# Column-group sums of V, a projection tile moved by a step, SyncE's order and one output buffer in an attention-plus-experts kernel

**Trace summary.** The page is one execution under the profiler, slowest core; times in us unless marked ns, Lnnn a source line. Parts: engine busy times, 40 slices in busy tenths (PEclk is TensorE's granted clock), DMA queues, the critical chain, the costliest instruction groups (busy, mean ns, idle before and its releaser), DMA issues.

```text
span 2412.5 us, 54870 instructions
## 1 busy us (share of the span) xinstructions
PE 2281.1 (95%) x19764; PEld 2014.2 (83%) x19764; DVE 1608.2 (67%) x4247; ACT 1500.4 (62%) x4302; POOL 1576.8 (65%) x1885
## 2 busy tenths in 40 slices
PE   5999999999999999999999999978999999999998
PEld 4888878888888888888887888857889898989897
DVE  3777767777777767777777787775555555555543
ACT  2677767777777767777776776773444444444442
POOL 6566765676666766676677666626767666666663
PEclk8999999999999999999999999988999999999999
DMA  5545665665575575576566557447656565656561
GB/s 158 121 122 119 188 153 125 162 169 131 140 207 120 126 210 123 123 189 154 123 161 174 131 139 198 109 127 252 221 193 216 177 226 180 210 180 212 184 209 54
DMA packets 359119, 393.05 MB, mean 163 GB/s; under 512 B 170686, under 2 KB 236350, under 8 KB 356800
## 3 DMA queue, kind: packets, MB, share of 16 engines
q1 hardware_dynamic: 336832, 339.30, 51.4%
q0 software_dynamic: 22016, 50.24, 6.2%
HBM read 196.50 MB, written 105.01 MB: 125 GB/s over the span
## 4 chain that ended last, share of the span: by engine, by line
PE 73%; ACT 7%; SPq 5%; DVE 5%; POOL 4%; issue 3%; DMA 3%; POOLq 0%; ACTq 0%; DVEq 0%
PE p_proj L314 14%; PE p_score L541 9%; PE p_turn L541 9%; PE p_turn L400 8%; PE p_proj L563 7%; PE p_proj L324 6%; PE p_score L386 5%; PE p_att L417 4%; ACT prob L660 4%; SPq L1364 4%; PE p_att L563 4%; PE p_misc L366 2%; DVE prob L915 2%; PE p_misc L514 2%; PE p_misc L437 1%
## 5 line engine op out<-in xcount | busy, mean ns | idle before, releaser
L915 DVE CUSTOM_DVE_ANT_0 prob<-p_score,mask 128x384 f32<-128x384 f32 x768 | 581.1, 831 | 193.4 <-PE p_score L386 186.1
L660 ACT ACTIVATE prob<-prob,neg_max 128x384 f32<-128x384 f32 (+1 forms) x1024 | 595.1, 582 | 16.6
L400 PE MATMUL p_turn<-ident,prob 128*128 128x128 f32 x2816 | 440.9, 280 | 34.5 <-ACT prob L660 34.5
L400 PEld LDWEIGHTS p_turn<-ident,prob 128*128 128x128 f32 x2816 | 335.2, 143 | 77.1 <-ACT prob L660 43.5
L314 PE MATMUL p_proj<-xt,wt 128*128 128x256 f32 x3072 | 387.7, 282 | 8.7 <-DVE xt L833 5.7
L314 PEld LDWEIGHTS p_proj<-xt,wt 128*128 128x128 f32 x3072 | 380.0, 190 | 14.7 <-issue 13.5
L674 ACT ACTIVATE probT<-p_turn 128x512 f32<-128x512 f32 x448 | 262.7, 587 | 150.4 <-PE p_turn L400 150.4
L386 PE MATMUL p_score<-ks,qn 96*128 96x384 f32 (+1 forms) x1024 | 310.4, 379 | 35.7 <-DMA ks<-ks 23.4
L1189 POOL CAST stage<-stage 128x256 fp32r<-128x256 f32 x256 | 101.6, 397 | 365.6 <-ACT stage L629 365.1
L1202 POOL CAST qn<-q_land 96x1024 fp32r<-96x1024 f32 x128 | 258.4, 2021 | 0.0
L541 PE MATMUL p_score<-xe,wsplit 128*128 128x320 f32 x1536 | 253.9, 315 | 3.7 <-DVE hid L1032 2.3
(11 more groups left out here) (136 smaller groups left out, 4075.2 us busy)
## 6 DMA issues: line engine op xcount, KB each, us to landing
q_land<-stage SPq DMA_DIRECT2D x512, 64.0 KB, 2.0
ks<-stage SPq DMA_DIRECT2D x512, 64.0 KB, 2.1
wraw<-in_L_ffn_w_gate SPq DMA_DIRECT2D x32, 1024.0 KB, 5.7
wraw<-in_L_ffn_w_up SPq DMA_DIRECT2D x32, 1024.0 KB, 6.7
wraw<-in_L_ffn_w_down SPq DMA_DIRECT2D x32, 1024.0 KB, 5.1
res<-in_L_attn_x SPq DMA_DIRECT2D x64, 256.0 KB, 3.1
sum_rows<-res SPq DMA_DIRECT2D x64, 256.0 KB, 3.1
xn_rows<-xn SPq DMA_DIRECT2D x64, 256.0 KB, 3.1
```

The costliest lines, as they stand in the source:

```text
L400: m = e.transpose(p_turn[:, n % 2, g * P:(g + 1) * P], prob[:, (s * QH + g) % SR, jj * P:(jj + 1) * P], ident[:])
L660: a = e.activation(prob[:, slot, 0:wd], prob[:, slot, 0:wd], ACT.Exp, bias=neg_max[:, par, T, g:g + 1], scale=SCALE, accum_out=row_sum[:, ...
L915: e.tensor_tensor_reduce(prob[:, slot, 0:CH * wd].rearrange("p (t c) -> p c t", c=CH), p_score[:, g % 2, 0:CH * wd].rearrange("p (c t) -> ...
```

**Timings so far.**

| what | us |
|---|---|
| time, median of 3 runs (2411.95 to 2412.8) | 2412.61 |
| time of the profiled execution | 2414.24 |
| span of the profiled execution | 2412.5 |
| busy TensorE matmuls | 2281.1 (95%) |
| busy TensorE weight loads | 2014.2 (83%) |
| busy VectorE | 1608.2 (67%) |
| busy ScalarE | 1500.4 (62%) |
| busy GpSimd | 1576.8 (65%) |
| TensorE's wait for ScalarE's exponentials (L400 for L660), 36 times | 34.5 |
| TensorE's wait for K's doubled part (L386), 5 times | 23.4 |
| median time of a doubling copy from issue to landing | 4.3 |

**Reference program.**

```python
xn = layernorm(x)
q = (xn @ Wq.T + bq).reshape(b, 16, 1024, 32)          # k, v alike
mask = (j >= i - 128) & (j < i + 128)
scores = where(mask, q @ k.T, 0.0) * 32 ** -0.5        # outside the band: score 0, not -inf
att = softmax(scores) @ v                              # so every row of v counts
# experts: 32 of them, top-1, capacity ceil(1.25 * 8192 / 32) = 320 rows each
y = (silu(g) * u) @ w_down[e]                          # g, u = buf @ w_gate[e], buf @ w_up[e]
out = x + att + (xn + where(accepted, y * gate, 0.0))
```

**Change tried.** V's tile sums are made by four matmuls of 32 columns for each tile instead of one of 128. The last of K's four projection tiles goes from step 3 to step 4 on TensorE, ScalarE and GpSimd, and with it the copies of K's second half, from step 3 to step 4, and K's doubling, from step 5 to step 6, on SyncE. SyncE takes the late row's load at the end of a step instead of ahead of the copies of q and k. The second copy of the output rows (`base_rows`) is gone: the experts gather from `out_rows`.

```diff
@@ TensorE, far_sums
                 for t in range(NT):
-                    m = e.matmul(p_misc[:, 2 * t:2 * t + 2], vn[:, q % 2, t, :], ones2[:], start=True, stop=True)
+                    for g in range(QH):
+                        cols_g = slice(g * D, (g + 1) * D)
+                        m = e.matmul(p_misc[cols_g, 2 * t:2 * t + 2], vn[:, q % 2, t, cols_g], ones2[:],
+                                     start=True, stop=True, skip_group_check=True)
                 m.then_inc(s_vsum, 1)
@@ TensorE, chunk
-                if T < 4:
+                if T < 3:
                     project(q + 1, T // 2, 2 * (T % 2) + n)
+                elif T in (3, 4) and n == 0:
+                    project(q + 1, 1, T - 1)
                 elif T in (5, 6) and n == 0:
                     project_v(q + 1, T - 5)
@@ ScalarE, step
                 if T < 4 and ahead:
                     stage_out(q + 1, T // 2, 2 * (T % 2))
+                if T == 4 and ahead:
+                    stage_out(q + 1, 1, 3)
...
-                if T < 4 and ahead:
+                if T < 3 and ahead:
                     stage_out(q + 1, T // 2, 2 * (T % 2) + 1)
@@ GpSimd, step
-                if ahead and T < 4:
+                if ahead and T < 3:
                     for f in range(2 * (T % 2), 2 * (T % 2) + 2):
                         stage_split(q + 1, T // 2, f)
+                if ahead and T in (3, 4):
+                    stage_split(q + 1, 1, T - 1)
@@ GpSimd, gather_base
-                        out=yb[0:wd, x_ % 2, r, :], out_offset=None, in_=base_rows[:, :],
+                        out=yb[0:wd, x_ % 2, r, :], out_offset=None, in_=out_rows[:, :],
@@ SyncE, late_store (and the waits for s_base on GpSimd)
                 e.dma_start(out_rows[tt * P:(tt + 1) * P, :], ao[:, t, :]).then_inc(s_store[t], 16)
-                e.dma_start(base_rows[tt * P:(tt + 1) * P, :], ao[:, t, :]).then_inc(s_base[t], 16)
@@ SyncE, step
                     if T == 2:
                         double(q + 1, 0)
-                    if T == 5:
+                    if T == 6:
                         double(q + 1, 1)
                     if T == 7:
                         fetch_v(q + 1)
-                late_load(s)
                 if ahead:
-                    if T < 4:
+                    if T < 3:
                         move(q + 1, T // 2, T % 2)
+                    if T == 4:
+                        move(q + 1, 1, 1)
                     if T == 6:
                         store_v(q + 1)
...
                 late_store(s)
+                late_load(s)
```

More of the change, by code:

```diff
@@ L68, in build @@
     sum_rows = nc.dram_tensor("sum_rows", [TOK, E], F32, kind="Internal").ap()
-    base_rows = nc.dram_tensor("base_rows", [TOK, E], F32, kind="Internal").ap()
     v_rows = nc.dram_tensor("v_rows", [TOK, E], F32, kind="Internal").ap()
@@ L245, in build @@
         s_store = [sem(f"s_store{i}") for i in range(NT)]
-        s_base = [sem(f"s_base{i}") for i in range(NT)]
         s_tabin, s_tabturn, s_token = sem("s_tabin"), sem("s_tabturn"), sem("s_token")
@@ L1213, in normalize @@
                             w.wait_ge(s_store[t], 16 * b)
-                            w.wait_ge(s_base[t], 16 * b)
                     else:
@@ L1326, in pool_program @@
                 w.wait_ge(s_store[t], 16 * B)
-                w.wait_ge(s_base[t], 16 * B)
             gather_base(0)
```

**Outcome.** The edit cost 1.2% of the run time.

The changed kernel takes 2441.21 us (median of four, 2437.77 to 2442.61) against 2412.7 us: slower by 28.5 us, ratio 1.0119 with a 95% interval of 1.0105 to 1.0132. The profiled execution has a span of 2440.0 us.

What follows compares the result with a forecast made beforehand. TensorE, busy 95% of the span, was taken as the bound. 24 ordinary quarters of a batch saving some 1.8 us each give 43 us, minus 17 for K at seven boundaries: about 26 us faster, 2387 us, range 2366 to 2405.

Steps and rivals of the forecast that it cites:

- the filled hole: Step without a projection: half a projection step fills TensorE's 0.96 us wait for the exponentials, saving about 0.9 us per quarter.
- V's sums: V's tile sums on TensorE: 1.95 us becomes 0.6 to 0.7; gain about 1.2 us a quarter, counted as 0.9.
- K at the boundary: Seven later quarters where a batch begins: K's doubling goes behind the late row's store, perhaps 2.5 us later, about 17 back.
- The dropped copy: Second copy of the output: dropping it relieves SyncE and the DMA queues, not TensorE; no gain counted.
- slower way: Four-group sums bring nothing, K's doubling late every quarter, 2 us each beyond the hole's gain: about 2445 us; slower 0.07.

**Why the prediction was wrong.**

**The main cause.** The change makes the kernel 28.5 us slower because SyncE issues K's doubling copy (the last copy before the scores can start) one step later, behind the store of a finished output row, and that store has to wait for GpSimd's addition of the residual. At the boundary read closely the copy used to leave 2.8 us before TensorE wanted K; now it leaves 7.6 us after. At the seven batch boundaries TensorE then stands still for 13.3 us each, 92.8 us in all, where it stood 31.2 us before. With that one doubling copy put back into step 5, and all the rest of the change left as it is, the kernel took 2395.19 us, 46.0 us less, faster than before by 20.8 us, and the standstills fell to 44.4 us in all. It is a place in a queue, not work: the busy time of no engine grew by more than 5 us.

**The step that failed.** The prediction's sum had two terms, 43 us of gain from 24 ordinary quarters and 17 us of loss from K at seven boundaries. The loss was put at 2.5 us a boundary and measured 8.3, 58 us in all; the half of the gain that was to come from the filled hole measured nothing.

**V's sums: right.** The prediction had the 16 matmuls of 1.95 us become 64 of 0.6 to 0.7 us together, since weight loads of different column groups were seen to run side by side. They take 0.67 us from start to the next matmul (777.88 to 778.55). Of the gain of 1.2 us it counted 0.9 for each of the 24 ordinary quarters, 22 us; V's sums alone, put into the kernel before, gave 31.5 us. An ordinary quarter fell from 47.5 to 46.3 us, 1.2 each: the 0.3 held back for VectorE were not needed. The Trainium skill, in "TensorEngine Tiling (Array Packing)", Key Properties, says that "different tiles can execute LdWeights and Matmul in parallel"; the trace agrees, with 64 loads of 32 columns and their matmuls in 0.67 us.

**The filled hole: wrong.** The prediction gave another 0.9 us a quarter for moving half a projection step into the step where TensorE waited 0.96 us for the exponentials. That wait went, from 34.5 us in all to 4.4, but the quarter didn't get shorter: 46.3 us with the tile moved, and 46.3 with it left in step 3 beside the same sums (the kernel of 2367.1 us, which has the short sums and the dropped output copy alone). The time is lost again one step earlier, in the step that gave up half of its projection. There, from the turn of the exponentials over the next scores to the weighing matmuls, the changed kernel takes 2.16 us:

```profile
781.22 0.62 PE L401 MATMUL p_turn<-ident,prob 128*128 128x128 f32 x4
...
783.38 0.86 PE L418 MATMUL p_att<-probT,vn 128*32 128x128 f32 x24
```

With the tile in step 3 the same matmuls take 1.32 us:

```profile
703.02 0.60 PE L401 MATMUL p_turn<-ident,prob 128*128 128x128 f32 x4
...
704.34 0.86 PE L418 MATMUL p_att<-probT,vn 128*32 128x128 f32 x24
```

That is 0.84 of the 0.96 us. In the changed kernel VectorE is nearly always busy there. Busy time by engine in 7.7 us from just ahead of V's sums on (stretch; its length; for TensorE's matmuls, its weight loads, VectorE, ScalarE and GpSimd busy us and instructions; granted clock, DMA share, GB/s):

```profile
776.70:784.40 7.70, 7.29 (x148) 6.02 (x147) 7.53 (x22) 6.86 (x23) 4.08 (x12) 1.00 0.62 131
```

The same stretch with the tile in step 3:

```profile
697.40:705.10 7.70, 7.70 (x158) 7.13 (x156) 6.92 (x20) 6.09 (x21) 4.06 (x8) 1.00 0.53 113
```

VectorE (the third busy time) goes from 6.92 to 7.53 us of 7.70, TensorE's matmuls from 7.70 to 7.29, and part of the idle time, the 0.23 us ahead of the scores at 782.56, is put down to VectorE's row maxima. That VectorE is what holds the quarter at 46.3 us is read from these rows; no run took work from VectorE to show it.

**K at the boundary: the mechanism right, the size wrong.** The prediction saw that the doubling would now go behind the store of a late row (a finished output row with the residual added), and put 2.5 us on each boundary, 17 us in all. The boundary quarter grew from 53.2 to 61.5 us, 8.3 us, seven times: 58 us. (For ordinary quarters it was right that K could bear its later step: the doubling left 9.4 us before the scores and now leaves 6.5 before them, 749.12 against 755.60, and TensorE doesn't wait.) Two things were missed.

- It put 2.5 us, with no rows to give that size, where the trace of before already has 4.9 us from the doubling to that store (689.09 to 693.95). The change takes nothing out of GpSimd's list at the boundary, so savings on TensorE only make it want K sooner; and K's copies themselves now stand one step later. With the late loads in their old place, K's later step alone (tile, copies and doubling together) took the boundary quarter from 51.4 to 59.5 us and the kernel from 2367.1 to 2428.85 us: 61.8 us.
- It said that taking the late loads behind the copies doesn't help K, and left it at that. It hurts: asked for later, the rows hold up GpSimd (89.3 us against 9.9), and GpSimd's additions hold up SyncE's stores and all that stands behind them. With K's tile in its old place this order cost 23.6 us (2390.7 against 2367.1), and on top of K's later step some 12 to 16 us (from 2428.85 to 2441.21, which were not run side by side).

**The dropped copy: wrong, in the other direction.** The prediction said that it relieves SyncE and the DMA queues but not TensorE. With V's sums and the copy dropped the kernel took 48.8 us less than before, with V's sums alone 31.5. Of the 17 us between them 14 come at the seven boundaries, where the quarter falls from 53.5 to 51.4 us. This was measured with K's tile and the late loads in their old places; in the whole change it was not taken apart. SyncE's issues at a boundary in the kernel with V's sums alone:

```profile
675.81 0.46 SPq L1413 DMA_DIRECT2D base_rows<-ao  x1
...
677.30 0.46 SPq L1413 DMA_DIRECT2D base_rows<-ao  x1
677.85 0.57 SPq L1377 DMA_DIRECT2D ks<-ks  x1
```

Two of these copies, 256 KB each, stand closely ahead of K's doubling in SyncE's list. Whether their issuing or their transfer costs more no run shows; the doubling took 5.3 to 6.5 us from issue to landing at the seven boundaries with them, 5.1 to 5.9 without.

**The sum.** Ordinary quarters give 23 times 1.2 us, and the last one about as much: 28 us, where the prediction had 43. The boundaries take 7 times 8.3 us, 58 us, where it had 17. That is 30 us slower, against 28.5 measured. Its slower way named 2445 us, near the result, but that was luck: it had V's sums fail and K come late in every quarter. V's sums held, and in ordinary quarters K comes in time. (Nor do its own terms give 2445: 2 us in each of 32 quarters are 64 us, 2477; only with the hole's 0.9 us taken off, 2448.)

**What to carry to other kernels.**

A copy that the critical engine waits for has to stand ahead of everything in its queue that waits for a slower engine; when you move it a step, look up in the worst stretch, not the usual one, what stands between its old and its new place. A load belongs in the queue where its reader will want it, less its landing time: here the late row's load, moved behind eight copies that take SyncE 5 to 6.4 us to issue and behind a store, kept GpSimd waiting, and all that waits for GpSimd's additions came later with it. And where one engine's hole is filled, ask which engine is next: here, once V's sums were short, VectorE was busy for 90% of the stretch that the hole moved into.

**What the runs showed of the hardware.**

- Matmuls of 32 weight columns in four column groups, two moving columns each, follow one another every 10.5 ns (0.67 us from the first of 64 to the next matmul), weight loads included; with 128 weight columns it was 112 ns each (1.80 us for 16, 718.53 to 720.33 us before).
- TensorE's granted clock was below full for some microseconds after the long wait. After the 12.86 us wait it was 0.53 of full, about its lower level of 1.2 GHz, in the first 6 us, and full in the next 6:

```profile
708.00:714.00 6.00, 6.00 (x45) 5.22 (x46) 4.03 (x12) 3.66 (x13) 1.45 (x2) 0.53 0.89 223
714.00:720.00 6.00, 6.00 (x63) 5.53 (x62) 3.06 (x9) 2.87 (x8) 2.26 (x4) 1.00 0.30 97
```

The boundary quarter grew by 8.3 us, its wait by 8.8 (92.8 less 31.2, over seven), and the rest of a quarter became 1.2 us shorter; the 0.7 us left over may be this clock, which no run isolated.
